# Expert outputs weighted at eviction and added into a token table by accumulating indirect stores, instead of gathered and combined by products

**Profiler page.** One profiled execution on the slowest core, in us unless ns is written; L12 is line 12 of the kernel. 1 busy time (PEld: TensorE's weight loads), 2 busy tenths in 40 slices (PEclk: granted clock), 3 DMA queues, 4 the chain that ended last, 5 costly groups with the idle time before them and its releaser, 6 DMA issues. The chain is left out here.

```text
span 1792.8 us, 31610 instructions
## 1 busy us (share of the span) xinstructions
PE 1632.5 (91%) x11976; PEld 1387.5 (77%) x11976; DVE 1083.2 (60%) x1968; ACT 763.5 (43%) x1348; POOL 130.2 (7%) x161
## 2 busy tenths in 40 slices
PE   6998499999999589899999999999999759999983
PEld 5786399999999289588787787878787459999981
DVE  3677566766667553156565565656555456677666
ACT  2434255555555132145454453535444234454430
POOL 1113200000000400200000000000000000000005
PEclk9999599999999889999999999999999779999997
DMA  6951355555665334241110112011112045556534
GB/s 181 403 212 38 120 196 201 203 208 211 211 211 211 99 142 152 74 126 35 32 52 23 49 26 57 19 57 40 35 46 64 10 174 211 209 187 213 211 129 119
DMA packets 86573, 232.82 MB, mean 130 GB/s; under 512 B 33327, under 2 KB 39855, under 8 KB 71375
## 3 DMA queue, kind: packets, MB, share of 16 engines
q1 hardware_dynamic: 75214, 200.16, 32.7%
q0 software_dynamic: 11264, 31.35, 5.4%
HBM read 180.41 MB, written 51.05 MB: 129 GB/s over the span
## 5 line engine op out<-in xcount | busy, mean ns | idle before, releaser
L1733 PE MATMUL banks<-a_ch,a_wm 128*128 128x362 f32 (+1 forms) x1024 | 285.4, 340 | 9.8 <-DVE a_cl L1894 9.8
L1047 DVE TENSOR_TENSOR e_lo<-e_raw,e_hi 128x2048 fp32r<-128x2048 f32 x98 | 224.4, 2290 | 94.9 <-ACT e_hi L1111 94.9
L1010 PE MATMUL banks<-e_xh,e_hi 128*128 128x256 f32 x768 | 217.9, 284 | 4.2 <-DVE e_xl L1063 4.2
L1010 PE MATMUL banks<-e_xl,e_hi 128*128 128x256 f32 x768 | 218.2, 284 | 0.0
L1010 PE MATMUL banks<-e_xh,e_lo 128*128 128x256 f32 x768 | 218.2, 284 | 0.0
L1111 ACT CAST e_hi<-e_raw 128x2048 fp32r<-128x2048 f32 x98 | 186.7, 1905 | 29.4 <-PE banks L1027 29.4
L1733 PEld LDWEIGHTS banks<-a_ch,a_wm 128*128 128x128 f32 x1024 | 185.9, 190 | 11.6 <-DVE a_cl L1894 11.2
L1907 DVE TENSOR_REDUCE a_nmax<-banks 100x1 f32<-100x822 f32 x128 | 123.6, 1007 | 76.1 <-PE banks L1767 76.1
L1733 PE MATMUL banks<-a_cl,a_wm 128*128 128x362 f32 (+1 forms) x512 | 168.7, 330 | 0.0
L1010 PEld LDWEIGHTS banks<-e_xh,e_hi 128*128 128x128 f32 x768 | 147.7, 192 | 10.4 <-issue 4.6
L1027 PE MATMUL banks<-e_hi,e_hh 128*128 128x512 f32 x384 | 152.6, 397 | 0.0
(11 more groups left out here) (278 smaller groups left out, 2980.9 us busy)
## 6 DMA issues: line engine op xcount, KB each, us to landing
e_raw<-wout SPq DMA_DIRECT2D x50, 1024.0 KB, 7.3
e_raw<-w SPq DMA_DIRECT2D x34, 1024.0 KB, 6.6
e_raw<-wgate SPq DMA_DIRECT2D x17, 1024.0 KB, 4.8
e_raw<-wup SPq DMA_DIRECT2D x17, 1024.0 KB, 5.0
slot_rows<-a_zero SPq DMA_DIRECT2D x33, 512.0 KB, 5.9
a_craw<-ctxT SPq DMA_DIRECT2D x32, 361.0 KB
e_xs<-slot_rows SPq DMA_DIRECT2D x18, 512.0 KB, 3.6
slot_outs<-e_y POOLq DMA_DIRECT2D x16, 512.0 KB, 3.2
```

The source lines that it names most:

```text
L1010: mm = nc.tensor.matmul(ps[:, bank, 0:CAP], w[:, cc, cut], x[:, cc, :], start=t == 0, stop=t == len(terms) - 1)
L1047: nc.vector.tensor_tensor(lo[g % 2][i], raw[q % RAW][:], hi[g % 2][i].bitcast(F32), ALU.subtract)\
L1733: mm = nc.tensor.matmul(ps[:, 6 + half, 0:wide], w[:, cc, cut], x[:, cc, start:start + wide], start=cc == 0 and t == 0, stop=cc == DC - 1 ...
```

**Old kernel.**

| | us |
|---|---|
| median of 3 runs | 1793.48 |
| profiled execution, own time | 1794.58 |
| its span in the trace | 1792.8 |
| PE busy | 1632.5 (91%) |
| DVE busy | 1083.2 (60%) |
| ACT busy | 763.5 (43%) |
| POOL busy | 130.2 (7%) |
| granted TensorE clock, mean | 0.952 |

**Reference program.**

```python
# layer 0: x + ffn0(layernorm(x))
probs = softmax(xf @ Wg.T + bg); tp, ti = top_k(probs, 2)
tp = tp / (sum(tp) + 1e-8); w = sum(one_hot(ti) * tp[..., None], axis=1)
h = gelu(einsum('td,efd->tef', xf, W1) + b1); y = einsum('tef,edf->ted', h, W2) + b2
out = einsum('ted,te->td', y, w); return x + out
# layer 1: x + ffn1(layernorm(x))
top_vals, top_idx = top_k(x @ w_router.T, 2); rw = softmax(top_vals)
h = silu(gate) * up; y = einsum('ebsf,edf->bsed', h, w_down)
out = sum(rw * take(y, top_idx)); out = layernorm(out) * ln_gamma + ln_beta
return x + out
```

**Change tried.** The row tables get two more columns, the token's number and its weight (514 floats a row), and there is one table for each layer. The weights are computed in the routing, token block by token block; the second copy of a row gets its own buffer, as its weight differs. The eviction in `experts` multiplies by the row's weight, in layer 0 two VectorE operations add the weighted b2 (loaded at the stage's start, broadcast to 128 partitions), and two indirect stores with an adding operation, one after the other, put the rows into `token_sums` at the token's row (padding rows go to 256 rows of their own). In layer 0 that table holds x beforehand, in layer 1 zeros. Both `combine` stages fall away; `project` loads x from the table and takes its statistics itself, and `finish` loads the sums and normalises.

```diff
+W = D + 2
-        self.rows = nc.dram_tensor("slot_rows", (E * SPAN + CAP, D), F32, kind="Internal").ap()
-        self.outs = nc.dram_tensor("slot_outs", (PASSES * CAP, D), F32, kind="Internal").ap()
+        self.rows = [nc.dram_tensor(f"slot_rows{n}", (E * SPAN + CAP, W), F32, kind="Internal").ap() for n in range(2)]
+        self.sums = [nc.dram_tensor(f"token_sums{n}", (CAP + B * T, D), F32, kind="Internal").ap() for n in range(2)]
...
+    def exponentials(self, nc, act, b, chosen, raised, all_experts):
+        act.wait_ge(chosen, 2 * b + 2)
+        if all_experts:
+            nc.scalar.activation(self.each[:], self.k.logits[:, b, :], ACT.Exp, bias=self.neg[:], accum_out=self.all[:])
+        nc.scalar.activation(self.second[:], self.k.best[:, 1, b:b + 1], ACT.Exp, bias=self.neg[:]).then_inc(raised, 1)
+
+    def weights(self, nc, dve, own, b, raised, all_experts, first, second, weighed):
+        dve.wait_ge(raised, b + 1)
+        own.link(nc.vector.tensor_scalar(self.den[:], self.second[:], 1.0, None, ALU.add))
+        if all_experts:
+            own.link(nc.vector.scalar_tensor_tensor(out=self.den[:], in0=self.all[:], scalar=1e-8, in1=self.den[:],
+                                                    op0=ALU.mult, op1=ALU.add))
+        own.link(nc.vector.reciprocal(first, self.den[:]))
+        nc.vector.tensor_tensor(second, first, self.second[:], ALU.mult).then_inc(weighed, 1)
...
# front
-    ZERO_ROWS = [(k.rows, r) for r in range(E * SPAN // CAP + 1)] + [(k.outs, r) for r in range(PASSES)]
+    ZERO_ROWS = [(k.rows[0], r) for r in range(E * SPAN // CAP + 1)] + [(k.sums[0], 0)] + [(k.sums[1], r) for r in range(4)]
+    COPIES = 5
...
+                for n in range(E * SPAN // CAP + 1):
+                    sp.dma_start(k.rows[1][CAP * n:CAP * (n + 1)].rearrange("(p s) d -> p (s d)", p=128), zero[:])\
+                        .then_inc(zeroed1, 16)
+                def x_out_of(some):
+                    for b in some:
+                        sp.wait_ge(x_done, b + 1)
+                        sp.dma_start(k.sums[0][CAP + T * b:CAP + T * b + T, :], k.x[:, b, :]).then_inc(x_out, 16)
...
+                    pool.wait_ge(weighed, b + 1)
+                    pool.wait_ge(labelled, 2)
+                    pool.wait_ge(copied, b + 1)
                     for j in range(2):
-                        pool.indirect_dma_start(out=k.rows[:, :],
+                        pool.indirect_dma_start(out=k.rows[0][:, :],
                                                 out_offset=bass.IndirectOffsetOnAxis(ap=k.slot[:, j, b:b + 1], axis=0),
-                                                in_=rows[:, b, :], in_offset=None).then_inc(scattered, 16)
+                                                in_=rows[:, b, :] if j == 0 else rows2[:, b % COPIES, :], in_offset=None)\
+                            .then_inc(scattered[b], 16)
...
+                def rows_copied(b):
+                    act.wait_ge(rn, b + 1)
+                    if b >= COPIES:
+                        act.wait_ge(scattered[b - COPIES], 32)
+                    nc.scalar.copy(rows2[:, b % COPIES, 0:D], rows[:, b, 0:D]).then_inc(copied, 1)
...
# experts
+                    sp.dma_start(b2[:].rearrange("p e d -> p (e d)"),
+                                 a["b2"].rearrange("e d -> (e d)").partition_broadcast(128)).then_inc(c_in, 16)
...
+                if gated:
+                    pool.wait_ge(lb_in, 16)
+                    for b in range(B):
+                        pool.tensor_tensor(k.x[:, b, :], k.x[:, b, :], lb[:], ALU.add).then_inc(made, 1)
...
-                    pool.dma_start(k.outs[bass.ds(j * CAP, CAP), :].rearrange("(s p) d -> p s d", p=128), y[:])\
-                        .then_inc(y_out, 16)
-                    pool.wait_ge(y_out, j * 16 + 16)
+                    for s in range(2):
+                        if s == 1:
+                            pool.wait_ge(y_out, j * 32 + 16)
+                        pool.sem_inc(issue, 1)
+                        pool.indirect_dma_start(out=k.sums[layer][:, :],
+                                                out_offset=bass.IndirectOffsetOnAxis(ap=dest[:, s:s + 1], axis=0),
+                                                in_=y[:, s, :], in_offset=None, compute_op=ALU.add).then_inc(y_out, 16)
+                    pool.wait_ge(y_out, j * 32 + 32)
...
-                    dve.wait_ge(c_in, 48)
+                    dve.wait_ge(c_in, 64)
...
-                    nc.vector.tensor_copy(y[:, 0, :], ps[:, 4, :]).then_inc(y_v, 1)
+                    dve.wait_ge(label_v, j + 1)
+                    nc.vector.tensor_tensor(dest[:], label[:, :, 0], dump[:], ALU.max)
+                    nc.vector.tensor_scalar(y[:, 0, :], ps[:, 4, :], label[:, 0, 1:2], None, ALU.mult).then_inc(y_v, 1)
+                    dve.wait_ge(y_v, j + 2)
+                    if not gated:
+                        for s in range(2):
+                            if s == 1:
+                                dve.wait_ge(y_a, j + 2)
+                            ins = nc.vector.scalar_tensor_tensor(
+                                out=y[:, s, :], in0=b2[:, bass.ds(e, 1), :].rearrange("p e d -> p (e d)"),
+                                scalar=label[:, s, 1:2], in1=y[:, s, :], op0=ALU.mult, op1=ALU.add)
+                        ins.then_inc(y_b, 1)
+                        dve.wait_ge(y_b, j + 1)
+                    labelled(j + 1)
...
-                    nc.scalar.copy(y[:, 1, :], ps[:, 5, :]).then_inc(y_a, 1)
+                    act.wait_ge(label_a, j + 1)
+                    nc.scalar.activation(y[:, 1, :], ps[:, 5, :], ACT.Copy, scale=weight1[:]).then_inc(y_a, 1)
...
-def combine(k, layer):
+def finish(k):
...
+                for b in range(B):
+                    sp.dma_start(z[:, b, :], k.sums[1][CAP + T * b:CAP + T * b + T, :]).then_inc(z_in[b], 16)
+                    if b == 0:
+                        sp.dma_start(lg[:], a["gam1"].partition_broadcast(T)).then_inc(g_in, 16)
+                for b in range(B):
+                    sp.wait_ge(fin, b + 1)
+                    sp.dma_start(a["out"][b], k.x[:, b, :]).then_inc(stored, 16)
+                sp.wait_ge(stored, 16 * B)
...
+                    pool.wait_ge(va, b + 1)
+                    pool.tensor_tensor(rs[:, b:b + 1], rs[:, b:b + 1], k.nhalf[:, 0:1], ALU.pow).then_inc(ri, 1)
...
+                def out(b):
+                    dve.wait_ge(ri, b + 1)
+                    dve.wait_ge(zs, b + 1)
+                    nc.vector.scalar_tensor_tensor(out=k.x[:, b, :], in0=z[:, b, :], scalar=rs[:, b:b + 1],
+                                                   in1=k.x[:, b, :], op0=ALU.mult, op1=ALU.add).then_inc(fin, 1)
...
+                    dve.wait_ge(z_in[b], 16)
+                    own.link(nc.vector.bn_stats(k.st[:, b, :], z[:, b, :]))
+                    own.link(nc.vector.bn_aggr(mv[:, b, :], k.st[:, b, :]))
+                    nc.vector.tensor_scalar(rs[:, b:b + 1], mv[:, b, 1:2], EPS, None, ALU.add).then_inc(va, 1)
...
+                    nc.vector.scalar_tensor_tensor(out=z[:, b, :], in0=z[:, b, :], scalar=mv[:, b, 0:1], in1=lg[:],
+                                                   op0=ALU.subtract, op1=ALU.mult).then_inc(zs, 1)
+                    if b >= 1:
+                        out(b - 1)
...
# project
+                for b in range(B):
+                    sp.dma_start(k.x[:, b, :], k.sums[0][CAP + T * b:CAP + T * b + T, :]).then_inc(x_in[b], 16)
...
-                for b in range(B):
-                    own.note(nc.vector.bn_aggr(mv[:, b, :], k.st[:, b, :]))
-                own.settle()
-                both_norms(k, mv, rs[:]).then_inc(va, 1)
                 low_of(0, lo[0][:], hi[0][:])
-                dve.wait_ge(ri, 1)
+                def statistics(n):
+                    for b in (n, n + 1):
+                        dve.wait_ge(x_in[b], 16)
+                        own.note(nc.vector.bn_stats(k.st[:, b, :], k.x[:, b, :]))
+                    own.settle()
+                    for b in (n, n + 1):
+                        own.note(nc.vector.bn_aggr(mv[:, b, :], k.st[:, b, :]))
+                    own.settle()
+                    both_norms(k, mv[:, n:n + 2], rs[:, n:n + 2]).then_inc(va, 1)
+
+                statistics(0)
+                statistics(2)
...
                 for b in range(B):
+                    if b in (1, 3):
+                        statistics(b + 3)
+                    dve.wait_ge(ri, b // 2 + 1)
...
# attend
+        rows2 = craw[DC - 1][0:T, 0:W]
...
+                    if cc == DC - 1:
+                        after(sp, scattered2, 16 * (b - 2))
...
+                def route_weights(b):
+                    after(dve, scattered2, 16 * b)
+                    dve.wait_ge(cl_done, DC * min(b + 3, B))
+                    own.note(nc.vector.tensor_copy(rows[b % 2][:, D:D + 1], r.ids[:, b:b + 1]))
+                    own.note(nc.vector.tensor_copy(rows2[:, D:D + 1], r.ids[:, b:b + 1]))
```

(108 more changed lines are left out.)

181 lines of the change are left out of this document (69 added, 112 removed).

**After the run.** Run time stayed within half a per cent, down by 0.48%.

The changed kernel takes 1785.34 us (median of 6 runs, 1783.8 to 1788.68) against 1794.28 us of the kernel before in the same comparison: ratio 0.9952, 95% interval 0.9939 to 0.9964, so 8.9 us less. The profiled execution has a span of 1782.7 us against 1792.8 us.

A forecast was written before the change was run, and what follows sets the result against it. TensorE was taken to bound most of the kernel and keep its work; minus 16 (layer 0) plus 6 (b2) plus 3 (routing) plus 2 (second attention) minus 6 (end) gave minus 11, so 1782.5 us, range 1768 to 1800.

The forecast's parts named there:

- The removed stage: Layer 0: the combining stage, from gathers at 596.3 us to the next stage at about 626, is 30 us long and goes.
- The adding stores in series: End of layer 0's last pass: bias operations and two adding stores take 9.2 instead of 4.3 us; about 6.5 us come back.
- The load of x and the statistics in the next stage: Stage after layer 0's experts: loading x (about 3 us) and statistics put some 7 us more on its VectorE chain.
- The wait for b2 in 128 copies: Start of the first expert stage: waits for 2.1 MB, 7.5 us at 279 GB/s, of which 6 us are counted.
- The routing: Routing: small VectorE operations added on a serial tail, plus 3 us.
- Second attention: Second attention: more work for VectorE and ScalarE between softmaxes, plus 2 us.
- Passes absorb the eviction work: Expert passes: extra eviction work costs nothing, as TensorE has three blocks to run before it needs the banks.
- The end: End of kernel: double store (plus 5), load (3 us), eight VectorE blocks of about 2.7 us, ending near 1781; net minus 6 us.
- minus 16: Net at layer 0: 30 us stage removed, about 6.5 us back for stores and bias, some 7 us in the next stage.
- The rival way to end slower: Adding stores land in 12 us, 17 us more per expert end; second attention 1 us a block more: about 1824 us; slower: 0.17.

**Why the prediction was right, and the step that missed.**

The change made the kernel 8.9 us faster (1794.28 to 1785.34 us), where 11 us were forecast; the two traces differ by 10.1 us. The main cause is that the two combining stages, in which TensorE had nothing but eight blocks of small products to do, shrank by 45.5 us in the traces: the one in layer 0 (29.1 us) is gone, the last stage fell from 43.4 to 27.0 us. With the layer 0 stage alone taken out of the old kernel, and its statistics moved, the kernel took 1767.17 us, 26.2 us less, so its length was on the path nearly in full. What the change took from the last stage was not tested by itself as a whole. 35.4 us came back elsewhere: 19.3 us in the two tails of the expert stages, 6.2 us in the stage that now loads x, 5.4 us at the start of the first expert stage, and 4.5 us in small sums.

- **The removed stage was forecast as 30 us long.** It was 29.1 us. The step holds.
- **The adding stores in series were forecast to land like the plain store, 3.6 us, after 1.0 us of issue, plus 1.5 us of bias operations in layer 0.** This step failed in size, as it put the adding at nothing: it gave plus 6.5 and plus 5 us for the two tails, and they grew by 11.2 us (6.35 to 17.5) and by 8.1 us (6.3 to 14.4). With the adding left out, and still in series, the tails were 13.4 and 10.5 us, 7.1 and 4.2 us more than before the change, which is near the forecast: adding costs some 2 us a store. With adding kept and both stores issued together they were 14.3 and 11.0 us, and the kernel took 1777.12 us: the order costs 3.3 us a tail. The price of an operation had been taken from transfers of another kind: the 3.6 us are the median landing of all transfers that touch `slot_outs`, the old table of expert outputs, gathers included, and the plain stores alone landed in 3.2 us.
- **The load of x and the statistics in the next stage: plus 7 forecast, plus 6.2 us measured.** In the old kernel without the combining stage of layer 0, where that load is missing and the statistics stand elsewhere, the stretch grew by only 1.4 us, so the other 4.8 us go to these two.
- **The wait for b2 in 128 copies: plus 6 forecast, plus 5.4 us measured.** VectorE sat idle for 17.2 us, until that transfer ended; with b2 waited for only at its first use the kernel took 1778.37 us and the stretch fell by 6.2 us. The rate of 279 GB/s from a stretch with other pauses made the price a little high; in the changed kernel the ten microseconds from 215 to 225 us, with b2 and the first weights under way, reached 349 GB/s.
- **The routing: plus 3 forecast, plus 1.8 us measured**, which a single pair of traces can't carry: kernels with the same first stage reached its end at 204.7 to 206.4 us in three executions without the change and at 206.6 to 208.2 us in five with it. The means differ by 1.8 us.
- **Second attention: plus 2 forecast, plus 1.3 us measured. Passes absorb the eviction work:** seven passes took 321.4 and 321.5 us. Both steps hold.
- **The start of the second expert stage was not in the sum.** That stage lost 1.3 us up to its last eviction. GpSimd adds the last bias to x there, and VectorE's subtraction beside it took 3.07 us, where one of the same size took 2.29 us elsewhere. No run leaves these additions out, so that they cost the 1.3 us is not shown; over all traces the stage's first eviction came 47.2 to 47.9 us after its load of rows with the change and 46.2 to 47.2 us without. In the trace of the changed kernel:

```profile
1449.02 12.96 POOL L1057 TENSOR_TENSOR x_res<-x_res,e_lb 100x512 f32<-100x512 f32 x8 [5.19 <-DMA e_lb<-bet]
```

```profile
1454.04 3.07 DVE L1155 TENSOR_TENSOR e_lo<-e_raw,e_hi 128x2048 fp32r<-128x2048 f32 x1 [0.21 <-ACT e_hi L1235]
...
1463.14 2.29 DVE L1155 TENSOR_TENSOR e_lo<-e_raw,e_hi 128x2048 fp32r<-128x2048 f32 x1 [0.56 <-ACT e_hi L1235]
```

- **The end: minus 6 forecast, minus 8.3 us measured.** The new last stage was forecast to save 11 us and saved 16.4 us, which covers the costlier stores. It starts from the weights already applied; halving the gathers alone in the old kernel cut that stage by only 7.7 us (1784.47 us in all), as a table load, weights, 16 diagonals, products and statistics stood behind them. In the new stage two sizes were missed in opposite directions: the load was forecast at 3 us and VectorE's first operation waited 5.6 us for it, and the 2.7 us a block were 2.33 us. The forecast also ended with VectorE's last operation (1787.1 us before). Behind it come the stores of the outputs, 5.7 us before and 3.6 us in the changed kernel, which stores each block as it is done; that gave 2.1 us that were not in the sum.

So the total was right partly by luck, as misses cancelled: minus 16 became minus 11.7 us at layer 0, since the tail cost 4.7 us more than forecast; the second expert stage lost 1.3 us that nobody had counted; and against that the end brought 2.3 us more, and the wait for b2, the routing and the second attention cost 2.5 us less. The rival way to end slower, adding stores that land in 12 us each, was right in direction (they are slower than plain ones) and far off in size: where GpSimd waited for one at the end of a layer, it landed in 4.0 to 4.1 us.

**What to carry to other kernels.**

A stage between barriers in which the bounding engine has little to do was worth nearly its whole length here (26.2 of 29.1 us), but what replaces it can land on its borders, where nothing covers it: here 35 of 45 us came back, most of it there. So price the last store before a barrier with its own kind (indirect, adding, in series), and ask of each wait whether the consumer needs that data yet and whether two transfers touch the same bytes at all. Putting the b2 wait at its first use and dropping the wait between two stores of different rows brought the changed kernel from 1785.34 to 1772.88 us.

An experiment that alters data can alter control flow: leaving the adding out gave a ninth pass of 35.6 us, and only the stretches around the stores could be compared.

**What the runs showed of the hardware.**

- An adding indirect store of 128 rows of 2 KB takes GpSimd 1.55 us to issue and 4.1 us more to land at the end of the second layer; a plain indirect one takes 0.96 us and 2.5 us. Each was waited for with no other store under way. The Trainium skill, DMA: Bandwidth & Descriptors, section "Rules for kernel authors", says that an accumulating transfer has to wait for an earlier one that touches the same bytes. In the run without the wait between the two stores of a pass all rows of a pair differ, and it took 8.2 us less than the changed kernel; no run here has two adding stores on the same row under way at once.
- The same adding store took 3.07 us to issue at the end of layer 0, where VectorE was in a subtraction with two inputs in SBUF (598.86 to 601.15 us), and 1.56 us when VectorE was idle. In the changed kernel's trace 22 of the 32 issues begin while such a subtraction of 2.29 us runs, and each ends 1.43 to 1.51 us after it. With plain indirect stores the issues that begin during the subtraction end 0.83 to 0.90 us after it, and the five that begin up to 0.1 us ahead of it take 0.96 to 0.97 us, as with VectorE idle. The direct store of the kernel before took 0.71 to 0.80 us to issue inside the same subtraction, as without it. The subtraction at the end of layer 0 in the changed kernel:

```profile
598.86 2.29 DVE L1155 TENSOR_TENSOR e_lo<-e_raw,e_hi 128x2048 fp32r<-128x2048 f32 x1
```

- VectorE's subtraction went from 2.29 to 3.07 us beside GpSimd's additions. The Trainium skill, SBUF — State Buffer, section "Who interferes with whom", says that a VectorE instruction with two inputs in SBUF contends with a GpSimd instruction that reads SBUF, and the trace agrees for these additions: the subtraction beside them took 2.86 to 3.30 us in the five traces with the change and 2.29 us in the three without.
- After the idle time around the layer change the clock granted to TensorE is 0.50 (1.2 of 2.4 GHz) from 600 to 630 us in the changed kernel, in which it is busy for 3.7 us, 0.67 on average from 630 to 640 us, in which it is busy for 8.1 us, and 1.00 (2.4 GHz) from 640 to 650 us.
